# Expert stage of a graph network with mixture of experts: TensorE's program as a loop on the engine, and four groups of weight buffers

**Profile.** One profiled execution on the slowest core, in us unless ns is written; L12 is line 12 of the kernel. 1 busy time (PEld: TensorE's weight loads), 2 busy tenths in 40 slices (PEclk: granted clock), 3 DMA queues, 4 the chain that ended last, 5 costly groups with the idle time before them and its releaser, 6 DMA issues. The chain is left out here.

```text
span 2905.4 us, 43557 instructions
## 1 busy us (share of the span) xinstructions
PE 2215.4 (76%) x11528; PEld 1302.4 (45%) x11554; DVE 1832.4 (63%) x5185; ACT 920.8 (32%) x2016; POOL 1781.9 (61%) x2144
## 2 busy tenths in 40 slices
PE   8999999947677737999978859999996577775000
PEld 3444444425455525666644325666664344443000
DVE  5777667524444439999951115777777477675756
ACT  1111111124454414677763314555554000000000
POOL 4555555566565428888636644777777555554776
PEclk9999999958998968999989979999998699898555
DMA  6655555458887736787749956666772699996999
GB/s 202 222 187 191 184 181 185 163 169 250 261 254 246 228 130 200 243 264 259 235 175 335 351 201 232 212 217 215 217 216 97 201 357 351 343 342 237 357 353 361
DMA packets 361541, 699.30 MB, mean 241 GB/s; under 512 B 51513, under 2 KB 85139, under 8 KB 361297
## 3 DMA queue, kind: packets, MB, share of 16 engines
q1 hardware_dynamic: 239816, 399.95, 40.2%
q0 software_dynamic: 76720, 218.39, 24.3%
q10 hardware_dynamic: 44761, 78.17, 7.5%
HBM read 426.08 MB, written 287.44 MB: 246 GB/s over the span
## 5 line engine op out<-in xcount | busy, mean ns | idle before, releaser
L2079 POOL DMA_INDIRECT xg<-n_rows,ids x219 | 219.8, 1004 | 158.6 <-PE psum L154 91.6
L148 PE MATMUL psum<-wl,xT 128*128 128x512 f32 x632 | 288.8, 600 | 0.0
L148 PE MATMUL psum<-wg,yT 128*128 128x512 f32 x632 | 286.3, 596 | 0.0
L148 PE MATMUL psum<-wr,xT 128*128 128x512 f32 x632 | 284.1, 592 | 0.0
L337 ACT ACTIVATE xb<-xa,xsc 128x512 f32<-128x512 f32 x79 | 64.2, 813 | 480.2 <-POOL xsc L397 480.1
L2251 POOL DMA_INDIRECT q<-slot_outputs,qs x158 | 168.4, 1066 | 74.3 <-issue 49.3
L1654 POOL DMA_INDIRECT slot_tokens<-sl x158 | 167.2, 1058 | 70.3 <-issue 65.9
L384 POOL TENSOR_TENSOR ve<-mv,epst 128x1 f32<-128x1 f32 x79 | 51.1, 646 | 254.4 <-DVE mv L439 254.4
L154 PE MATMUL psum<-ident,xg 128*128 128x128 f32 x876 | 150.3, 305 | 73.4 <-issue 39.3
L2194 DVE COPY gT<-psum 128x512 f32<-128x512 f32 x219 | 142.1, 684 | 97.4 <-PE psum L154 71.7
L684 POOL DMA_INDIRECT gl<-xl_rows,idx x118 | 129.7, 1099 | 118.1 <-DVE vv L736 65.1
(11 more groups left out here) (322 smaller groups left out, 5453.7 us busy)
## 6 DMA issues: line engine op xcount, KB each, us to landing
slot_outputs<-yo ACTq DMA_DIRECT2D x54, 1024.0 KB
x_rows<-x SPq DMA_DIRECT2D x158, 256.0 KB
edge_sums<-eo SPq DMA_DIRECT2D x29, 1056.0 KB
edge_sums<-go SPq DMA_DIRECT2D x29, 1024.0 KB
xT<-in_xTt SPq DMA_DIRECT2D x79, 256.0 KB
xl_rows<-xl SPq DMA_DIRECT2D x79, 256.0 KB
xr_rows<-xr SPq DMA_DIRECT2D x79, 256.0 KB
residual_rows<-xb SPq DMA_DIRECT2D x79, 256.0 KB
```

What stands on the lines that cost most here:

```text
L148: last = nc.tensor.matmul(ps, lhs[:, k, :], rhs[:, k, :], start=(k == 0), stop=(k == DK - 1))
L2079: pool.indirect_dma_start(xg[:, t % 8, :], None, XN3, bass.IndirectOffsetOnAxis(ids[:, t:t + 1], 0), bounds_check=NP - 1, oob_is_err=False ...
```

**Old kernel.**

| | before |
|---|---|
| time, median of 3 runs (lowest to highest) | 2894.62 us (2878.71 to 2895.78) |
| the profiled execution, its time | 2907.13 us |
| its span | 2905.4 us |
| mean granted TensorE clock, as a share of full speed | 0.892 |
| busy over the span: TensorE, VectorE, GpSimd, ScalarE | 76%, 63%, 61%, 32% |
| expert stage, first to last gelu | 2294 to 2660 us |

**Task.**

```python
# x: (10000, 512), sel: (10000, 2) expert of each row, W1: (64, 512, 32), W2: (64, 32, 512)
C = 4 * T * k // E                       # slots of one expert
buf = jnp.zeros((E, C, d), x.dtype).at[se, posc].add(xr)
h = jax.nn.gelu(jnp.einsum('ecd,edf->ecf', buf, W1), approximate=False)
y = jnp.einsum('ecf,efd->ecd', h, W2)
out = y[se, posc] * keep[:, None].astype(x.dtype)
return out.reshape(T, k, d)              # then the mean over the two, added to x
```

**Change tried.** The ring of weight buffers shrinks from six groups to four. TensorE's program of the stage becomes: four turns written out, then a loop on the engine whose body is four turns of four tiles each, from group 4 to group 51, then the rest written out. Every wait in the loop compares a semaphore with a value worked out from the loop's register. The order of TensorE's work is the same. ScalarE's, SyncE's, VectorE's and GpSimd's programs stay straight-line code; of them the weight loads change, whose buffers and waits go by the ring's size (`WR`), in code that isn't in the diff: `sp.wait_ge(p_up, g - WR + 1)` and `act.wait_ge(p_dn, tiles(g - WR)[-1] + 1)`.

```diff
--- before.py
+++ after.py
@@ -34,7 +34,7 @@
 MC = ME * MF
 CAP = 4 * N * 2 // ME
 SLOTS = -(-CAP // P)
-WR = 6
+WR = 4
 LISTED = (2 * N + ME * (P - 1)) // P
 DROPPED = 200000.0
 SKIP = 20000.0
@@ -2081,46 +2081,64 @@
 
             @block.tensor
             def _(pe):
-                def turn(t):
-                    pe.wait_ge(p_ld[t % 8], 16 * (t // 8 + 1))
-                    if t >= 2:
-                        pe.wait_ge(p_T, t - 1)
-                    tr4(bank[t % 2], xg[:, t % 8, :]).then_inc(p_tr, 1)
-
-                def up(g):
-                    pe.wait_ge(p_T, tiles(g)[-1] + 1)
-                    pe.wait_ge(p_w[g % WR], 16 * sum(len(tiles(k)) for k in range(g % WR, g + 1, WR)))
-                    if g >= 2:
-                        pe.wait_ge(p_h, g - 1)
+                def warm(g, least):
+
+                    return not isinstance(g, int) or g >= least
+
+                def turn(g, s, k):
+                    r = 4 * (s % 2) + k
+                    pe.wait_ge(p_ld[r], 8 * g + 16 * (s // 2 + 1))
+                    if warm(g, 1) or 4 * s + k >= 2:
+                        pe.wait_ge(p_T, 4 * g + (4 * s + k - 1))
+                    tr4(bank[k % 2], xg[:, r, :]).then_inc(p_tr, 1)
+
+                def landed(g, s, n):
+
+                    return 16 * g + 64 * (s // WR) + 16 * n
+
+                def up(g, s, n):
+                    pe.wait_ge(p_T, 4 * g + (4 * s + n))
+                    pe.wait_ge(p_w[s % WR], landed(g, s, n))
+                    if warm(g, 1) or s >= 2:
+                        pe.wait_ge(p_h, g + (s - 1))
                     for k in range(DK):
-                        for t in tiles(g):
-                            j = t % 4
-                            last = nc.tensor.matmul(bank[2 + g % 2][MF * j:MF * (j + 1), 0:P],
-                                                    we1[:, g % WR, j, k * MF:(k + 1) * MF], gT[:, t % 8, k, :],
+                        for j in range(n):
+                            last = nc.tensor.matmul(bank[2 + s % 2][MF * j:MF * (j + 1), 0:P],
+                                                    we1[:, s % WR, j, k * MF:(k + 1) * MF], gT[:, 4 * (s % 2) + j, k, :],
                                                     start=(k == 0), stop=(k == DK - 1))
                     last.then_inc(p_up, 1)
 
-                def down(g):
-                    pe.wait_ge(p_h, g + 1)
-                    pe.wait_ge(p_v[g % WR], 16 * sum(len(tiles(k)) for k in range(g % WR, g + 1, WR)))
-                    for t in tiles(g):
-                        j = t % 4
-                        if g >= 1:
-                            pe.wait_ge(p_y, t - 3)
-                        nc.tensor.matmul(bank[4 + j], hg[MF * j:MF * (j + 1), g % 2, :],
-                                         we2[MF * j:MF * (j + 1), g % WR, :], start=True, stop=True).then_inc(p_dn, 1)
-
-                for g in range(NG + 2):
-                    if g < NG:
-                        for t in tiles(g)[:2]:
-                            turn(t)
-                    if 1 <= g <= NG:
-                        up(g - 1)
-                    if g < NG:
-                        for t in tiles(g)[2:]:
-                            turn(t)
-                    if g >= 2:
-                        down(g - 2)
+                def down(g, s, n):
+                    pe.wait_ge(p_h, g + (s + 1))
+                    pe.wait_ge(p_v[s % WR], landed(g, s, n))
+                    for j in range(n):
+                        if warm(g, 1) or s >= 1:
+                            pe.wait_ge(p_y, 4 * g + (4 * s + j - 3))
+                        nc.tensor.matmul(bank[4 + j], hg[MF * j:MF * (j + 1), s % 2, :],
+                                         we2[MF * j:MF * (j + 1), s % WR, :], start=True, stop=True).then_inc(p_dn, 1)
+
+                def count(g):
+
+                    return len(tiles(g)) if 0 <= g < NG else 0
+
+                def one_turn(g, s, new, mid, old):
+                    for k in range(min(new, 2)):
+                        turn(g, s, k)
+                    if mid:
+                        up(g, s - 1, mid)
+                    for k in range(2, new):
+                        turn(g, s, k)
+                    if old:
+                        down(g, s - 2, old)
+
+                whole = (NG - 1) // WR * WR
+                for s in range(WR):
+                    one_turn(0, s, count(s), count(s - 1), count(s - 2))
+                with pe.Fori(WR, whole, WR) as g:
+                    for s in range(WR):
+                        one_turn(g, s, 4, 4, 4)
+                for s in range(NG + 2 - whole):
+                    one_turn(whole, s, count(whole + s), count(whole + s - 1), count(whole + s - 2))
 
             @block.scalar
             def _(act):
```

**Estimate beforehand.** It took a closed circle through ScalarE (gelu, second product, four loads), 6.87 to 7.82 us per group, to set the pace. At 0.6 us more in 51 groups, +30 us, it predicted 2922 us, range 2875 to 2980.

**Effect.** Slower: a run takes 0.95% more time than it did.

| | before | after |
|---|---|---|
| time, median of 10 runs each, taken side by side (lowest to highest) | 2893.35 us (2878.71 to 2905.74) | 2919.4 us (2911.09 to 2929.37) |
| ratio, 95% interval | | 1.0095 [1.0072, 1.0118] |
| span of the profiled execution | 2905.4 us | 2926.5 us |
| first weight load of ScalarE's queue to third gelu | 34.3 us | 41.1 us |
| third to fiftieth gelu, 47 groups | 325.4 us, 6.92 each | 345.7 us, 7.35 each |

The kernel became slower by about 1%. The three stretches of the stage are differences of start times in the timelines. They hold +6.8, +20.3 and -9.3 us; the stage also begins 3.7 us later in this execution, by code that the change doesn't touch. That is +21.5 us at the last gelu, and +21.1 us of span.

The account below looks back on a forecast made before the run.

Parts of the forecast that it names:

- this circle: ScalarE in mid-stage: gelu, second product, wait to first load, four loads, next gelu; 6.87 to 7.82 us per group.
- the terms of the circle: Mid-stage: gelu 0.28 us, second product 1.14 to 2.09, 0.73 to the first load, loads 4.72 us.
- the price of a group: Stage's groups whose loads wait for a buffer: estimated 0.6 us more for each of 51.
- The sum's +30 us: Whole stage: 0.6 us more for each of the 51 groups whose loads wait for a buffer, +30 us.
- The length of the circle: ScalarE's turn in mid-stage: 6.87 to 7.82 us, or 7.90 to 8.85 us with 1.03 us before the gelu.
- the 1.03 us ahead of the gelu: ScalarE, from the last weight load to the next gelu: 1.03 us in the kernel before, which might stay.
- the first sum: ScalarE's circle without the 1.03 us before the gelu: 6.87 to 7.82 us per group.
- From the end of the product to the first load: ScalarE's queue: 0.73 us, the distance at which its loads started after the store was issued.
- The issue of four loads: ScalarE's sequencer: its four weight loads per group take 4.72 us to issue.
- The loop and the first weights counted as nothing: TensorE's loop (register waits, less instruction fetching) and the smaller ring of first weights: both counted as costing nothing.
- The way to the other side: Before the transposes: fetching, 2.7 us per group, paces the stage; loop saves 0.9 us in 51, 2850 us. Faster by over 1%: 0.16.

**Why the prediction was right, and where its terms were off.**

**The cause.** The prediction said that four groups of weight buffers, with loads issued three groups ahead, make ScalarE's loads of group g+3 wait for the second product of group g-1, whose gelu ScalarE has only just run, and that this circle (gelu, product, four load issues, next gelu) then sets the pace. That is the main cause of the measured loss, 1.0095 [1.0072, 1.0118]. The ring of four alone, with the straight-line program, gave 1.0118 [1.0085, 1.015]; the changed kernel with its loads two groups ahead, so that they wait for a product one group older, gave 1.0009 [0.9988, 1.003]; and the kernel before with all its six groups of buffers, but with loads five groups ahead, gave 1.0151 [1.013, 1.0171]. So it is the distance between ring size and lead that counts, four less three or six less five, and not the number of buffers.

**The time.** 2922 us was forecast, and 2919.4 us was measured, 26 us above the kernel before. Part of that closeness is luck: the terms of the circle were off in ways that cancel, and the price of a group was a guess within the circle's bounds. The sum's +30 us on 2894.6 us would also have given 2925 us; why the forecast was 3 us lower was not said. The chances leaned slightly wrong: slower by over 1% had 0.48 and within 1% had 0.36, and the ratio's middle lies just inside 1%, as did the forecast itself (0.95%).

**The length of the circle.** It was put at 6.87 to 7.82 us, or 7.90 to 8.85 us if the 1.03 us ahead of the gelu stayed. It didn't stay: the gelu now follows the last load after 0.10 us in the median, so the first sum was the right one. That its lower end was the very 6.87 us of the kernel before is a coincidence of two different sums. Measured were 7.29 us in the median. Two terms were off, in opposite directions. From the end of the product to the first load 0.73 us was assumed, by the distance that a load had from the store before it; two turns of the changed kernel show 1.42 us (2447.28 to 2448.70) and 1.52 us (2454.24 to 2455.76). The issue of four loads was put at 4.72 us, a row above its median of 4.47 us, and took 3.77 us in the median. Both have one cause. Each load first reads its expert number into a register; the first of these four reads stands between the product and the first load, the other three between the loads. The first rose from 0.29 to 0.96 us in the median and the other three together fell from 1.82 to 1.12 us, with 2.11 and 2.14 us for all four. So that time moved from one term to the other, and the sum hardly noticed; why it stands at the first read once ScalarE has waited was not tried. The small steps from gelu to product (0.13 us in the median) and from last load to gelu (0.10 us) were not in the sum.

**The price of a group.** 0.6 us in each of 51 groups was estimated, 30 us in all. Between the third and the fiftieth gelu a group costs 0.43 us more (7.35 against 6.92 us), 20.3 us in 47 groups.

**Fill and drain.** The sum had no term for them. By the gelus, 6.8 us were lost up to the third gelu and 9.3 us came back behind the fiftieth. That is mostly the gelu falling behind its input and catching up again. In the kernel before, the third gelu starts 3.0 us and the fiftieth 0.04 us after the first product that is its input; in the changed one it is 10.4 and 9.9 us, and 0.07 us at the last gelu. Counted by the ends of those products, the way from the first load to the third group takes 31.3 us before and 30.7 us after, and the way from the fiftieth group to the last 29.6 and 30.2 us. So fill and drain cost next to nothing, and all of the loss but the later start of the stage lies between the third group and the last: 18.4 us, or 0.35 us in each of 52.

**The loop and the first weights counted as nothing.** Both were right. With the circle open, that is with loads that wait for a product one group older, the looped and the straight-line program both stand at 1.0009, with intervals of 0.2% to either side, and the shorter ring of the first weights alone gave 0.9993 [0.997, 1.0017]. With the circle closed, straight-line code gave 1.0118 and the loop 1.0095, on different occasions and with intervals that overlap, so that a small effect of the loop there is not excluded.

**The way to the other side.** It held that idle time without a shown releaser ahead of the transposes, 118.0 us in 300 us, was code being fetched, and that a loop taking a third of it away would end at 2850 us. The changed kernel shows 63.0 us in the same window, but 36.5 us more at the same place as a wait for VectorE's copy, which the kernel before doesn't show. Two kernels that differ in the loop alone, both with the circle open, settle it. From 2340 to 2590 us the straight-line one fetched 16 packets (0.26 MB) on one instruction queue and the looped one none, and the idle time ahead of the transposes was 92.2 us in both, all of it without a shown releaser in the first and 53.6 us of it put down to VectorE's copy in the second. They took 2883.84 and 2885.2 us. So the loop took this fetching away, and neither the idle time nor the pace changed: the fetching was not what paced the stage.

**What stays open.** With the circle open, the groups take 6.5 to 6.9 us in the median (6.80, 6.79 and 6.50 us in the three kernels tried with it open, 6.90 us in the profile of the kernel before, whose execution was a long one of 2907 us). The DMA engines read as full there (share 1.02 to 1.04, 350 to 360 GB/s from 2350 to 2600 us), which suggests that they set that pace; no run took bytes away to show it. Nor was the clock's part in the circle set apart: from 2300 to 2600 us the granted clock was 0.87 to 0.89 in the three kernels with the circle closed and 0.92 to 0.95 in the four with it open, and the second product, a link of the circle, took 1.14 us in most turns and around 2.1 us in others. The lower clock may be a consequence of the waiting; that was not tried.

**What to carry to other kernels.**

When a ring of buffers shrinks, work out ring size less lead, and then look at who else does work in the program of the engine that issues the loads. If the release that the load waits for follows from something this same engine did one step ago, every step becomes the sum of the whole circle, although the issuing engine itself computes for little of it (ScalarE for 1.94 of 50 us here). Issuing the loads one step later kept the small ring here and gave the whole loss back. The length of the circle was bounded beforehand from durations in the timeline (6.87 to 7.82 us, and 7.29 us measured in the median), though two of its terms were off in opposite directions. To see such a circle in a trace, measure from the moment at which an instruction's input is complete to its start (2.25 us before and 10.06 us after, here for the gelu), rather than by the idle time's named cause.

**What the runs showed of the hardware that was not expected.**

Issuing a small load whose address comes from a register is dear: four of them take 3.4 to 5.4 us of ScalarE's sequencer, while the DMA instruction itself has a median of 0.33 us. The register read ahead of each had a median of 518 ns in the kernel before and 290 ns in the one after, with single ones of over 1 us in both. But the four reads of a turn take 2.11 and 2.14 us together: when ScalarE has waited for a product ahead of them, the first is long (0.96 us in the median) and the others are near the shortest seen (0.28 us); without that wait it is the other way round (0.29 us, and 0.66 us for the others). Why was not tried.

TensorE's loop of 16 tiles a body, with its waits compared with values from a register, cost nothing measurable beside straight-line code (2885.2 against 2883.84 us). One instruction queue's packets went from 16 to none in 250 us with it, and the idle time ahead of the transposes stayed at 92.2 us, though most of it was then put down to another cause. A fall in one row of a table of waits says nothing until the other rows of the same instructions are added to it.
